# First products pass by pass, VectorE and ScalarE reordered, and one weight's halves summed by DMA, in a gated graph network

**Profile.** The page is one execution under the profiler, slowest core; times in us unless marked ns, Lnnn a source line. Parts: engine busy times, 40 slices in busy tenths (PEclk is TensorE's granted clock), DMA queues, the critical chain, the costliest instruction groups (busy, mean ns, idle before and its releaser), DMA issues.

```text
span 120.4 us, 1950 instructions; the slowest of 8 cores (120.1 to 120.4 us)
## 1 busy us (share of the span) xinstructions
PE 112.7 (94%) x587; PEld 95.1 (79%) x587; DVE 82.2 (68%) x150; ACT 60.8 (51%) x100; POOL 7.4 (6%) x16
## 2 busy tenths in 40 slices
PE   4978989999999999999999999999999999999960
PEld 3756977888988888988888978888988889888960
DVE  0468799974999807988419698159787088846672
ACT  3152593599656547166373258272564561176050
POOL 4202000300000000000000000000000000000530
PEclk9999999999999999999999999999999999999997
DMA  2999900000004520025400107300225100255404
GB/s 68 156 276 311 315 10 8 0 3 0 0 0 178 124 52 0 0 87 141 113 7 5 63 29 180 79 0 0 87 101 143 25 0 0 90 144 118 170 21 163
DMA packets 9516, 9.83 MB, mean 82 GB/s; under 512 B 1185, under 2 KB 7073, under 8 KB 9506
## 3 DMA queue, kind: packets, MB, share of 16 engines
q1 hardware_dynamic: 9074, 9.45, 27.3%
q10 hardware_dynamic: 432, 0.26, 0.8%
HBM read 6.04 MB, written 3.67 MB: 81 GB/s over the span
## 4 chain that ended last, share of the span: by engine, by line
PE 82%; DVE 6%; issue 4%; DMA 2%; POOL 1%; ACT 1%; DVEq 1%; ACTq 0%; POOLq 0%
PE ps_r L313 14%; PE ps_r L315 14%; PE ps_r L314 14%; PE ps_h L314 9%; PE ps_h L315 9%; PE ps_h L313 9%; PE ps_a L313 4%; PE ps_a L314 4%; PE ps_a L315 4%; DMA x_in<-dram_x 2%; POOL rstd L296 1%; DVE stats L656 1%; DVE hT_lo L701 1%; DVE normed L681 1%; DVE nat_lo L687 1%
## 5 line engine op out<-in xcount | busy, mean ns | idle before, releaser
L313 PE MATMUL ps_r<-a_hi,mat_hi 128*128 128x512 f32 x48 | 19.1, 398 | 0.0
L315 PE MATMUL ps_r<-a_hi,mat_lo 128*128 128x512 f32 x48 | 19.0, 397 | 0.0
L314 PE MATMUL ps_r<-a_lo,mat_hi 128*128 128x512 f32 x48 | 19.0, 395 | 0.0
L775 DVE TENSOR_TENSOR nat_lo<-moved,nat_hi 128x512 fp32r<-128x512 f32 x8 | 5.2, 688 | 15.7 <-ACT nat_hi L589 15.7
L547 ACT ACTIVATE a_hi<-ps_a 128x512 fp32r<-128x512 f32 x12 | 7.1, 599 | 15.7 <-PE ps_a L315 15.6
L569 ACT ACTIVATE z<-ps_r,bias_z 128x512 f32<-128x512 f32 x12 | 8.2, 689 | 11.6 <-PE ps_r L315 11.6
L313 PE MATMUL ps_r<-hT_hi,mat_hi 128*128 128x512 f32 (+1 forms) x28 | 10.4, 373 | 1.1 <-DVE mat_lo L719 0.5
L313 PE MATMUL ps_a<-mat_hi,nat_hi 128*128 128x256 f32 x40 | 11.4, 284 | 0.0
L315 PE MATMUL ps_a<-mat_hi,nat_lo 128*128 128x256 f32 x40 | 11.3, 281 | 0.0
L314 PE MATMUL ps_a<-mat_lo,nat_hi 128*128 128x256 f32 x40 | 11.2, 281 | 0.0
L555 ACT ACTIVATE r<-ps_r,bias_r 128x512 f32<-128x512 f32 x12 | 8.2, 689 | 6.0 <-PE ps_r L315 6.0
(11 more groups left out here) (114 smaller groups left out, 247.6 us busy)
## 6 DMA issues: line engine op xcount, KB each, us to landing
bounce<-blocks SPq DMA_DIRECT2D x10, 256.0 KB, 2.0
moved<-bounce SPq DMA_DIRECT2D x38, 64.0 KB, 2.3
w_nat<-dram_w SPq DMA_DIRECT2D x3, 512.0 KB, 8.3
u_nat<-dram_u SPq DMA_DIRECT2D x2, 256.0 KB, 7.8
x_in<-dram_x SPq DMA_DIRECT2D x1, 512.0 KB, 9.2
dram_out<-y_out SPq DMA_DIRECT2D x1, 512.0 KB, 3.2
dram_out<-y_out SPq DMA_DIRECT2D x3, 128.0 KB, 2.0
x_in<-dram_x SPq DMA_DIRECT2D x2, 128.0 KB, 2.5
```

The source lines that it names most:

```text
L313: pe.matmul(dst, st_hi, mv_hi, start=first, stop=False, skip_group_check=True)
L314: pe.matmul(dst, st_hi, mv_lo, start=False, stop=False, skip_group_check=True)
L315: return pe.matmul(dst, st_lo, mv_hi, start=False, stop=last, skip_group_check=True)
L775: nc.vector.tensor_tensor(chunk(nat_lo[q], k), moved_chunk(q, k), chunk(bits(nat_hi[q][:]), k), ALU.subtract).then_inc(nat_split, 1)
```

**Starting point.**

| measure | value |
|---|---|
| time, median of 3 runs | 124.54 us (122.28, 124.54, 136.83) |
| time of the profiled execution | 121.99 us |
| span of the profile, slowest core | 120.4 us |
| TensorE (PE) busy | 112.7 us, 94% |
| VectorE (DVE) busy | 82.2 us, 68% |
| ScalarE (ACT) busy | 60.8 us, 51% |
| GpSimd (POOL) busy | 7.4 us, 6% |
| TensorE in the chain that ended last | 82% |
| granted clock, mean of the two dies | 0.996 and 0.995 |

**Task.**

```python
def _L0_gnn_ref(x, in_mat, out_mat, w3_w, w3_b, u3_w, u3_b, w4_w, w4_b, w5_w, w5_b, u5_w, u5_b):
    h = x
    for _ in range(3):
        a_in = jnp.einsum('nm,bmd->bnd', in_mat, h)
        a_out = jnp.einsum('nm,bmd->bnd', out_mat, h)
        av = jnp.concatenate([a_in, a_out], axis=-1)
        z = jax.nn.sigmoid(_lin(av, w3_w, w3_b) + _lin(h, u3_w, u3_b))
        r = jax.nn.sigmoid(_lin(av, w4_w, w4_b) + _lin(h, u3_w, u3_b))
        hv = jnp.tanh(_lin(av, w5_w, w5_b) + _lin(r * h, u5_w, u5_b))
        h = (1.0 - z) * h + z * hv
    return h

h = jnp.maximum(_layernorm(x, axis=-1), 0.0)        # x is (32, 256, 256)
return x + _L0_gnn_ref(h, adj, adj, ...)            # both matrices are adj (256, 256)
```

**Patch.** In the first segment the products of the aggregate, U3, W4, W5, W34 and U5 are no longer made three by three: all high by high ones of a stage come first, then those with the low part of one side, then those with the low part of the other, each behind a wait of its own. The filler products go. VectorE and ScalarE take the first segment's work in another order, and the second group is rounded and split batch by batch. Of the third weight only the first half is loaded by the queue of SyncE, ahead of the fourth and fifth weights; its second half is added onto it by a DMA that GpSimd issues with `accum_op`, where VectorE had summed the halves. The semaphore of the two bias loads becomes two. Functions `r_product`, `hv_products` and `z_product` remain for the later segments.

```diff
-BRIDGE = 6
...
             sp.dma_start(u_nat["u3"][:], weights["u3"]).then_inc(loaded["u3"], 16)
+            sp.dma_start(w_sum["w3"][:], weights["w3"][:, 0:KC]).then_inc(loaded["w3"], 16)
             sp.dma_start(w_nat["w4"][:], weights["w4"]).then_inc(loaded["w4"], 16)
             sp.dma_start(w_nat["w5"][:], weights["w5"]).then_inc(loaded["w5"], 16)
-            sp.dma_start(bias_cols[:], bias_cols_in).then_inc(loaded["bias"], 16)
-            sp.dma_start(w_nat["w3"][:], weights["w3"]).then_inc(loaded["w3"], 16)
+            sp.dma_start(bias_cols[:], bias_cols_in).then_inc(loaded["cols"], 16)
             sp.dma_start(x_in[1][:], x[1]).then_inc(x1_loaded, 16)
             sp.dma_start(u_nat["u5"][:], weights["u5"]).then_inc(loaded["u5"], 16)
-            sp.dma_start(bias_rows[:], bias_rows_in).then_inc(loaded["bias"], 16)
+            sp.dma_start(bias_rows[:], bias_rows_in).then_inc(loaded["rows"], 16)
...
             for b in range(GB):
                 inverse_root(0, batch(b), b + 1)
+            pool.wait_ge(loaded["w3"], 16)
+            pool.dma_start(w_sum["w3"][:], weights["w3"][:, KC:2 * KC], accum_op=ALU.add).then_inc(w_summed["w3"], 16)
             inverse_root(1, slice(0, RB), GB + 1)
...
                     for b in range(GB):
+                        if s < GROUPS:
+                            pe.wait_ge(second_split, b + 1)
                         mm = aggregate(s % GROUPS, c, b)
...
             def first_aggregate(b):
                 half = slice(b * N, (b + 1) * N)
+
+                def one_pass(nat, mat, first, stop):
+                    for c in range(KC):
+                        for m in range(NCH):
+                            mm = pe.matmul(ps_a[:, c, half], nat[0][:, b * NCH + m, c * P:(c + 1) * P],
+                                           mat[:, ADJ, m, :], start=first and b == 0 and m == 0,
+                                           stop=stop and m == NCH - 1, skip_group_check=True)
+                        if stop:
+                            mm.then_inc(agg_done, 1)
+
                 pe.wait_ge(mat_hi_ready, ADJ + 1)
-                for m in range(NCH):
-                    i = b * NCH + m
-
-                    pe.wait_ge(first_split, i + 1)
-                    for c in range(KC):
-                        cols = slice(c * P, (c + 1) * P)
-
-                        pe.matmul(ps_a[:, c, half], nat_hi[0][:, i, cols], mat_hi[:, ADJ, m, :],
-                                  start=i == 0, stop=False, skip_group_check=True)
-                        pe.matmul(ps_a[:, c, half], nat_lo[0][:, i, cols], mat_hi[:, ADJ, m, :],
-                                  start=False, stop=False, skip_group_check=True)
+                pe.wait_ge(first_hi_ready, (b + 1) * NCH)
+                one_pass(nat_hi, mat_hi, True, False)
                 pe.wait_ge(mat_ready, ADJ + 1)
-                for c in range(KC):
-                    for m in range(NCH):
-                        mm = pe.matmul(ps_a[:, c, half], nat_hi[0][:, b * NCH + m, c * P:(c + 1) * P],
-                                       mat_lo[:, ADJ, m, :], start=False, stop=b == GB - 1 and m == NCH - 1,
-                                       skip_group_check=True)
-                    if b == GB - 1:
-                        mm.then_inc(agg_done, 1)
+                one_pass(nat_hi, mat_lo, False, False)
+                pe.wait_ge(first_split, (b + 1) * NCH)
+                one_pass(nat_lo, mat_hi, False, b == GB - 1)
             def first_u3(b):
                 half = slice(b * N, (b + 1) * N)
+
+                def one_pass(mat, turned_state, first):
+                    for o in range(KC):
+                        for k in range(KC):
+                            pe.matmul(ps_r[:, o, half], mat[:, U3, k, o * P:(o + 1) * P],
+                                      turned_state[0][:, k, half], start=first and b == 0 and k == 0,
+                                      stop=False, skip_group_check=True)
+
+                pe.wait_ge(hT_hi_ready, b + 1)
+                pe.wait_ge(mat_hi_ready, U3 + 1)
+                one_pass(mat_hi, hT_hi, True)
                 pe.wait_ge(hT_split, b + 1)
+                one_pass(mat_hi, hT_lo, False)
+                pe.wait_ge(mat_ready, U3 + 1)
+                one_pass(mat_lo, hT_hi, False)
+
+            def one(dst, mat, st, o, k, mv, start, stop):
+                return pe.matmul(dst[:, o, :], st[:, mat, k, o * P:(o + 1) * P], mv[:, k, :],
+                                 start=start, stop=stop, skip_group_check=True)
+
+            def first_r():
+
+                pe.wait_ge(mat_hi_ready, W4 + 1)
+                for k in range(KC):
+                    pe.wait_ge(a_hi_ready, k + 1)
+                    for o in range(KC):
+                        one(ps_r, W4, mat_hi, o, k, a_hi, False, False)
+                pe.wait_ge(mat_ready, W4 + 1)
                 for o in range(KC):
-                    cols = slice(o * P, (o + 1) * P)
                     for k in range(KC):
-                        triple(ps_r[:, o, half], mat_hi[:, U3, k, cols], mat_lo[:, U3, k, cols],
-                               hT_hi[0][:, k, half], hT_lo[0][:, k, half], b == 0 and k == 0, False)
+                        one(ps_r, W4, mat_lo, o, k, a_hi, False, False)
+                for o in range(KC):
+                    for k in range(KC):
+                        pe.wait_ge(a_split, k + 1)
+                        mm = one(ps_r, W4, mat_hi, o, k, a_lo, False, k == KC - 1)
+                    mm.then_inc(r_pre_done, 1)
+
+            def first_hv_of_a():
+
+                pe.wait_ge(mat_hi_ready, W5 + 1)
+                for part in (a_hi, a_lo):
+                    for o in range(KC):
+                        for k in range(KC):
+                            one(ps_h, W5, mat_hi, o, k, part, part is a_hi and k == 0, False)
+                pe.wait_ge(mat_ready, W5 + 1)
+                for o in range(KC):
+                    for k in range(KC):
+                        one(ps_h, W5, mat_lo, o, k, a_hi, False, False)
+
+            def first_z():
+
+                pe.wait_ge(mat_hi_ready, W34 + 1)
+                for part in (a_hi, a_lo):
+                    for o in range(KC):
+                        if part is a_hi:
+
+                            pe.wait_ge(r_ready, o + 1)
+                        for k in range(KC):
+                            one(ps_r, W34, mat_hi, o, k, part, False, False)
+                pe.wait_ge(mat_ready, W34 + 1)
+                for o in range(KC):
+                    for k in range(KC):
+                        mm = one(ps_r, W34, mat_lo, o, k, a_hi, False, k == KC - 1)
+                    mm.then_inc(z_pre_done, 1)
+
+            def first_hv_of_rh():
+
+                pe.wait_ge(mat_hi_ready, U5 + 1)
+                for k in range(KC):
+                    pe.wait_ge(rh_hi_ready, k + 1)
+                    for o in range(KC):
+                        one(ps_h, U5, mat_hi, o, k, rh_hi, False, False)
+                pe.wait_ge(mat_ready, U5 + 1)
+                for o in range(KC):
+                    for k in range(KC):
+                        one(ps_h, U5, mat_lo, o, k, rh_hi, False, False)
+                for o in range(KC):
+                    for k in range(KC):
+                        pe.wait_ge(rh_split, k + 1)
+                        mm = one(ps_h, U5, mat_hi, o, k, rh_lo, False, k == KC - 1)
+                    mm.then_inc(hv_pre_done, 1)
...
             turn(0, 0)
             first_aggregate(0)
-            for _ in range(BRIDGE):
-                pe.matmul(ps_h[:, 0, :], ones[:, 0:P], ones[:], start=True, stop=True, skip_group_check=True)
-            pe.wait_ge(mat_ready, U3 + 1)
             first_u3(0)
             turn(0, 1)
             first_aggregate(1)
             first_u3(1)
-            pe.wait_ge(mat_ready, W4 + 1)
-            r_product(0)
-            pe.wait_ge(mat_ready, W5 + 1)
-            hv_products(0, W5)
-            pe.wait_ge(mat_ready, W34 + 1)
-            z_product(0)
-            pe.wait_ge(mat_ready, U5 + 1)
-            hv_products(0, U5)
+            first_r()
+            first_hv_of_a()
+            first_z()
+            first_hv_of_rh()
             for b in range(GB):
                 turn(1, b)
-            pe.wait_ge(second_split, 1)
             aggregate_group(1)
...
-            def round_second():
-
-                for b in range(GB):
-                    act.wait_ge(normed_ready[1][b], NCH)
-                nc.scalar.activation(nat_hi[1][:], normed[1][:], ACT.Relu).then_inc(second_hi_ready, 1)
+            def round_second(b):
+
+                act.wait_ge(normed_ready[1][b], NCH)
+                nc.scalar.activation(nat_hi[1][:, batch(b)], normed[1][:, batch(b)],
+                                     ACT.Relu).then_inc(second_hi_ready, 1)
...
             round_turned(0, (1,))
             round_matrix(W4, w_summed["w4"], 1)
             round_a(0)
+            copy_turned(0, (0,))
```

(150 more changed lines are left out.)

**Predicted.** TensorE was taken to set the time from about 16.1 us, VectorE close behind. With 1.8 us won earlier expected to survive, about 1.9 us off the lowest earlier time, 122.3 us, gave 120.4 us, range 119.3 to 122.4 us.

**Effect.** The kernel now needs 1.6% less time.

| kernel | time, median | lowest to highest | runs |
|---|---|---|---|
| before | 123.5 us | 122.28 to 136.83 | 4 |
| after | 120.34 us | 120.17 to 120.84 | 4 |

The ratio is 0.9839, with a 95% interval of 0.9819 to 0.986: 1.6% faster. The ratio compares fast runs alone and leaves out two slow runs of the kernel before, of 136.83 and 124.54 us. The span of the slowest core went from 120.4 to 118.5 us.

What follows compares the result with a forecast made beforehand.

Steps and rivals of the forecast that it cites:

- statistics of the second batch 0.9 us earlier: Second batch's chain, first segment: statistics start near 8.8 instead of 9.72 us, as the turned split moves behind them; 0.9 us.
- one sum out of the way: VectorE ahead of the second turned split: one of two sums goes, about 0.6 us of the 1.29.
- U3 products 1.8 us earlier: Second batch, first segment: U3 products at 14.3 instead of 16.13 us, 1.8 us earlier.
- the early passes: First segment on TensorE: first passes need only high parts; second batch's aggregate put at 12.8 to 14.3 us.
- the gain survives the stretch behind it: Full stretch such as 20 to 24 us: 1.8 us survives, with VectorE's new order putting low parts ahead of passes.
- one sum of 0.69 us: VectorE, third weight: it loses this sum, which a DMA now makes, helping the 1.8 us survive.
- the second group's batch-wise splits: Second group: splitting it batch by batch may add 0.1 to 0.2 us.
- its 1.55 us: Filler products on TensorE in the first segment, counted within around 3.4 us idle or filler, not all removable.
- its loss as the danger: Start without filler: lower clock makes some 6 us of products up to twice as long; 124.8 us, slower-by-over-2% chance 0.08.
- the accumulating DMA might stall VectorE: Alternative danger: DMA lands after 19 us, stalling in-order VectorE; net loss 2.5 us, 124.8 us, slower-by-over-2% chance 0.08.

**Why the prediction was right, and where it was not.**

The prediction was 120.4 us in a range of 119.3 to 122.4 us, and 120.34 us was measured.

**The main cause.** TensorE waited in the first segment for low parts: on the profiled core before 0.86 us for the first batch's, 1.55 us of filler and 0.50 us for U3's, and 0.48 us for the second batch's turned one. The change shortens these waits by two things that need one another: products in passes, so that those that need only high parts go first; and new orders on VectorE and ScalarE, with the statistics and root of the second batch ahead of low parts. Two more hold what these win: a second group that is ready when TensorE gets there, and a sum less on VectorE. The first W4 product moved from 17.44 to 15.40 us and the second group's first U3 product from 32.65 to 30.41 us (medians of eight cores), and the median span from 120.2 to 117.85 us. With products put back to three by three, all else new and no filler, the time was 122.35 us (ratio 0.9987 to before, 0.9959 to 1.0015), and with the filler put back as well 122.11 us (0.9973, 0.9944 to 1.0001). With the passes in the old orders, also without filler, it was 122.78 us (1.004, 1.0011 to 1.0069). So the new orders alone are worth at most about half a per cent, the passes alone nothing, and both together give 1.6%.

**The size of the first segment's gain.** I forecast statistics of the second batch 0.9 us earlier, one sum out of the way, and U3 products 1.8 us earlier. The statistics came 1.0 us earlier (median 8.54 against 9.54 us), the second batch's U3 products 1.9 us (14.00 against 15.93 us) and the first W4 product 2.0 us. This step held. What it left open is how the parts work together: it added them up, 0.9 us and 0.6 us and the early passes. They don't add. TensorE takes its list in order, and without the passes the second batch's turn stands behind a wait of 1.3 to 2.0 us for U3's low part; without the new orders, the passes run into the second batch's normalisation (0.36 us) and its turned low part (0.20 us).

**That the gain survives the stretch behind it.** I said that VectorE, nearly full at 20 to 24 us, would keep up because it loses one sum of 0.69 us. The gain did survive, and that sum was needed for it, closer than I knew. With the third weight's halves summed by VectorE again the time was 121.59 us (0.9935, 0.9917 to 0.9954): the rows show TensorE waiting 0.25 us for U5's low part and 0.3 us for the second group's. By the ratios over half of the gain is gone (0.96 of 1.61 per cent), but cores 0 to 3 ran at a lower granted clock in these runs (mean 0.993, against 0.997). Core spans at a mean clock of at least 0.998 have medians of 120.2 us before, 118.0 us after and 118.55 us with this sum, so that a quarter of the gain is shown to go with it.

**The term that was mis-sized.** I gave the second group's batch-wise splits 0.1 to 0.2 us on top. With that group handled as before, its first U3 product came at 31.51 instead of 30.41 us, 1.1 us, and the time was 121.41 us (0.9896, 0.9815 to 0.9977): more than after by 0.7 us going by the ratios, and by 1.07 us going by the medians. The wait for the whole group's low part put the aggregate 0.96 us back. Those splits are no extra; they hold half of what the first segment wins. In the kernel before, TensorE met that low part without a wait, and a TensorE that comes 2 us early needs it sooner. The forecast had the surviving 1.8 us rest on VectorE's lost sum and on low parts that come ahead of their passes, and gave these splits next to nothing; that 120.4 us came out so near to 120.34 us is in this part luck.

**The filler.** I counted its 1.55 us among the time that could be won, and named its loss as the danger. Taken away alone, it made the kernel before 1.0% slower (123.57 us, ratio 1.0075 to 1.0128), with the granted clock at a mean of 0.62 in the profiled core's stretch from 13 to 16 us. It lay inside a wait of TensorE and cost nothing. In the kernel after, products fill that place: from the first aggregate on no wait of TensorE was over 0.9 us on any core, and its granted clock stayed at its upper level of 2.4 GHz on all eight cores through this stage. That this is why it can do without the filler is likely but not shown: with the products put back three by three and no filler, TensorE waited 1.3 to 2.0 us there, and the clock stayed up too. That the accumulating DMA might stall VectorE did not come about: it landed 16.4 to 17.6 us in, and the difference followed without a wait on any core.

**Open.** Of the 1.2 us by which the third weight's sum on VectorE moved the time 0.55 to 0.7 us are the sum's at an equal clock; whether the lower clock of cores 0 to 3 in those runs comes from it or from the chip is not shown. Of what is new on VectorE and ScalarE only the second group's handling and the third weight's sum were undone by themselves, so how much the early statistics alone bring is not shown either. Runs of the kernel after and of the experiments were not taken side by side, but each against the kernel before.

**What to carry to other kernels.**

Where a product is split into parts that are ready at different times, give the engine that runs its list in order the products by when their parts come, not by output, and reorder the makers of the parts together with it: each alone may be worth nothing. Follow a gain to the next hand-over, since an engine that comes 2 us early meets makers that were just in time. Filler inside a wait is free while the wait is there; take it out only together with the wait.

**What the runs showed of the hardware.**

The length of one idle stretch did not settle the clock. In the kernel before without its filler the six cores that fell (mean granted clock 0.72 to 0.81 from 10 to 16 us) had waited 1.9 us for U3's low part, and the two that did not had waited 2.1 and 2.2 us. The kernel after with its products put back three by three, also without filler, waited 1.3 us on six cores and 1.6 and 2.0 us on the other two, and no core fell (1.00 from 8 to 30 us on all eight).

GpSimd's root of the second batch (2 columns) took 0.70 us on all eight cores after, where VectorE splits the turned state out of PSUM beside its first 0.4 us, and 1.04 us on all eight before, where VectorE subtracts two SBUF tiles from the start. The first batch's root, with VectorE idle beside it, took 0.71 us in both. The rows are core 4 after:

```profile
10.69 0.70 POOL L295 TENSOR_TENSOR rstd<-var_eps,neg_half 128x2 f32<-128x2 f32 x1 [3.55 <-DVE var_eps L737]
11.64 1.04 POOL L301 DMA_DIRECT2D w_sum<-dram_w  x1 [0.26 <-issue]
```

The Trainium skill ("GPSIMD Engine Reference", section "Specifications") says that GpSimd shares its SBUF interfaces with VectorE and contends with VectorE instructions that have two SBUF inputs; the trace agrees here, 1.04 against 0.70 us. The root of the second group (4 columns) does not follow it so simply: it took 1.35 us before and 1.94 us after, both beside such instructions, 1.92 us with the third weight summed on VectorE and no DMA on GpSimd, and 1.33 us with the products put back three by three and VectorE's list as after. Why these differ is open, and spans on GpSimd are rough.

The accumulating DMA of 256 KB took 5.2 to 6.2 us from issue to landing, while the loads of the other queue still ran (DMA share 0.97 from 12 to 16 us on core 4), and 1.03 to 1.09 us of GpSimd's time.
